# Quantised 3x3 convolution and mixture of experts: gate products of images 1 to 3 on VectorE straight from the PSUM bank, GpSimd only sums

## The chip, the cores and the metric

The kernel runs on the 8 cores of one Trainium2 chip, four of the 32 images on each core. The metric is the device time of the slowest core in microseconds. Engines: PE is TensorE, DVE is VectorE, ACT is ScalarE, POOL is GpSimd, SP is the queue that issues DMAs. Each engine works through its own instructions in order and waits on semaphores.

## The reference, cut to what matters

```python
# x: (32, 64, 56, 56)
ws = mean(abs(w)); dqw = clip(round(w / ws), -1, 1) * ws
xs = 127 / max(abs(x), axis=(0, 2, 3)); dqx = clip(round(x * xs), -128, 127) / xs
x = conv3x3(dqx, dqw) + bias                      # 64 -> 64 channels, padding 1

xn = group_norm(x, 32 groups) * scale + bias      # 2 channels per group, per image
t = xn as tokens of 64 channels                   # 56*56 tokens per image
top2 of softmax(t @ Wg) over 8 experts, renormalised to sum 1 -> gates
g = t @ w1[e] + b1[e]; u = t @ w3[e] + b3[e]      # 64 -> 128, each of the 8 experts
ye[e] = (silu(g) * u) @ w2[e] + b2[e]             # 128 -> 64
out = x + sum over e of gates[e] * ye[e] + the same block with the shared weights
```

All eight experts are computed for every token; the gate of an expert that is not among the top two is zero.

## The kernel before

Rows of an image are split by parity over the two halves of the 128 partitions, so an image is `[128, 1568]`, and it is worked in four tiles of 392 columns. A first phase (to about 90 us) reads all 32 images on every core for the channel maxima of the quantisation; then come the convolutions of images 0 and 1, the group norm of image 0, and the four bodies, one per image `p`. A body is 36 steps `k`: steps 0 to 3 are the shared expert (`e` = 0) on tiles 0 to 3, steps 4 to 35 are eight routed experts on tile 0, then on tile 1, and so on.

In a step PE runs `up_g` and `up_u` (L1259, L1275: eight matmuls at L1255 into two of three PSUM slots), ACT runs `silu` (L697), DVE runs `hidden` (L1025, the product of `u` plus bias and the silu), and PE runs `down` of an earlier step (L1294, into one of two PSUM banks `ye`). `up_g(k)` waits for `hidden(k-2)`. To step 13 of image 0 one down is done in each step; from step 14 on (BATCH_FROM) the downs of steps k-3 and k-2 stand together in each odd step k, so that PE works in pairs of steps. The last two downs of an image stand behind its body. After them comes the convolution of image p+2 (only in bodies 0 and 1).

Each down result is then evicted by ACT with bias `b2` into a ring of 12 SBUF tiles (`expert_out`, L709), and multiplied by the gate row: `mix` on DVE (L1049) or `gate` on POOL (L542). POOL adds every product to `acc` (L553). For a shared step `mix` adds the eviction and the residual `x1` into `acc` (L1038). In images 1 to 3 POOL does 14, 14 and 12 of the 32 routed products, in image 0 four. The last four steps of image 3 are multiplied and added on DVE (L1058).

Beside the steps of image p, image p+1 is prepared, one operation at a time at steps given by constants (`AT_...` for bodies 1 and 2, `FIRST_...` for body 0): `stats` (L895), mean and variance through PE and ACT, `rstd` on POOL (L520), `apply` (L929, the normalised image `xn` on DVE), `t_high` (L623, ACT, the rounded token), `t_low` (L939, DVE, its remainder), `route` (L1189, router matmuls), `logits` (L1199), `top2` (L953, twelve small DVE operations), `exp` (L526, POOL, four parts), `gates` (L982, eight small DVE operations), `gate_rows` (L1210, PE, copied by ACT at L591). In `top` (L948) DVE waits for the semaphore of the small operation that it has just issued before anything else.

The gate rows then go through DRAM: SP stores them (L446), waits for that (L487, L473), and loads them broadcast to all partitions (L452, two DMAs of 784 KB for each tile, two tile buffers). SP's order at the end of an image: `store_gates(p+1)`, `store(p, 2)` (L459, the finished tile 2), wait, `load_gates` tile 0, `store(p, 3)`, `load_gates` tile 1. A shared mix writes `acc[t]` and so waits for the `store` of the image before (`stored[t]`). `gate_rows(p+1)` stands between the two last downs of image p, before most of the convolution.

## Time and profile before

| | |
|---|---|
| median of 3 runs | 512.67 us (512.29 to 514.17) |
| the profiled execution | 512.1 us, span of its slowest core (core 4) 510.6 us |
| spans of the 8 cores | 505.6 to 510.6 us |
| PE, DVE, ACT, POOL busy | 78%, 70%, 50%, 44% of the span |

The shares are means over the span, with the load phase (PE idle to 76 us) in them; read stage by stage, PE is close to full in the bodies. An instruction's duration includes a part that overlaps the next one on the same engine, so the distance of two starts says more than a duration.

### The profile page before, as it was taken

Reading aid. Unit: us, or ns where it says so; the run is one execution under the profiler, and the core shown is the slowest. Engines: PE = TensorE matmul, PEld = TensorE weight load, DVE = VectorE, ACT = ScalarE, POOL = GpSimd, SP = SyncE. Lnnn points to the kernel's source line nnn. Section 1 sums busy time; section 2 is a strip of 40 time slices with the busy share of each in tenths; the row PEclk is TensorE's granted clock in tenths of the full one; section 3 lists DMA queues with packets and bytes.
Section 4 is the critical chain, followed back from the end, with each engine's and each line's share of the span. In section 5 each row is a group of like instructions: output and inputs, shape, how many; then the busy total and the mean of one; then the engine's idle time right before and its main releaser. Section 6 shows DMA issues by size and latency. Waiting matters only on the chain.

```text
span 510.6 us, 8271 instructions; the slowest of 8 cores (505.6 to 510.6 us)
## 1 busy us (share of the span) xinstructions
PE 399.2 (78%) x2102; PEld 291.7 (57%) x2102; DVE 356.6 (70%) x476; ACT 257.2 (50%) x360; POOL 226.5 (44%) x213
## 2 busy tenths in 40 slices
PE   0000003997999987899999999999999989999994
PEld 0000003995667554678767675876767647777662
DVE  2668968656687688875896878269867785555655
ACT  0010000554585554636786665367766655666663
POOL 6000000040140369682277587703955964276564
PEclk9999999997999999999999999999999999999999
DMA  7899899330003817619205350480062308306410
GB/s 216 286 337 320 284 294 322 129 104 1 1 1 88 174 47 160 142 41 234 83 3 126 84 140 0 112 182 1 1 143 79 65 24 198 72 1 143 124 37 16
DMA packets 12844, 61.46 MB, mean 120 GB/s; under 512 B 2816, under 2 KB 5504, under 8 KB 10624
## 3 DMA queue, kind: packets, MB, share of 16 engines
q1 hardware_dynamic: 10992, 59.01, 42.7%
q10 hardware_dynamic: 1808, 1.93, 1.3%
q8 instruction: 19, 0.31, 0.3%
q14 instruction: 25, 0.20, 0.2%
HBM read 54.91 MB, written 3.61 MB: 115 GB/s over the span
## 4 chain that ended last, share of the span: by engine, by line
PE 50%; DVE 16%; DMA 15%; issue 10%; ACT 4%; POOL 3%; DVEq 1%; SPq 1%; POOLq 0%; ACTq 0%
PE slot L1255 28%; PE ye L1294 14%; DMA amring<-in_x 12%; PE slot L1120 6%; DVE h L1025 4%; DVE amall L771 3%; ACT s L697 2%; DMA amring<-gates_d 2%; POOL acc L553 2%; DVE prod L1049 2%; POOL ew L526 1%; DVE mstage L1025 1%; PE ye L1189 1%; DVE tokb L939 1%; DVE st L895 0%
## 5 line engine op out<-in xcount | busy, mean ns | idle before, releaser
L1255 PE MATMUL slot<-toka,mw 128*128 128x392 f32 x576 | 208.9, 363 | 16.6 <-DVE h L1025 9.4
L1255 PE MATMUL slot<-tokb,mw 128*128 128x392 f32 x576 | 197.6, 343 | 0.0
L697 ACT ACTIVATE s<-slot,b_sb 128x784 f32<-128x784 f32 x144 | 131.4, 914 | 69.5 <-PE slot L1255 68.9
L1025 DVE SCALAR_TENSOR_TENSOR h<-slot,b_sb,s 128x784 f32<-128x784 f32 x108 | 111.5, 1032 | 75.6 <-ACT s L697 65.5
L1255 PEld LDWEIGHTS slot<-toka,mw 128*128 128x128 f32 x576 | 109.2, 190 | 69.1 <-issue 65.9
L553 POOL TENSOR_TENSOR acc<-acc,prod 128x392 f32<-128x392 f32 x80 | 85.3, 1066 | 117.9 <-DVE prod L1049 114.4
L1255 PEld LDWEIGHTS slot<-tokb,mw 128*128 128x128 f32 x576 | 109.8, 191 | 0.0
L1294 PE MATMUL ye<-h,w_sb 128*64 128x392 f32 x432 | 88.4, 513 | 0.9 <-DVE h L1025 0.7
L709 ACT ACTIVATE yes<-ye,b_sb 128x392 f32<-128x392 f32 x108 | 63.2, 587 | 39.0 <-PE ye L1294 35.3
L771 DVE TENSOR_REDUCE amall<-amring 128x1 f32<-128x1568 f32 x28 | 49.5, 1784 | 18.5 <-DMA amring<-in_x 18.0
L553 POOL TENSOR_TENSOR acc<-acc,pprod 128x392 f32<-128x392 f32 x44 | 48.7, 1107 | 9.0 <-POOL pprod L542 9.0
L514 POOL TENSOR_TENSOR mw<-mstage,mw 128x256 fp32r<-128x256 f32 x9 | 6.3, 739 | 91.9 <-ACT mw L671 91.9
L1025 DVE SCALAR_TENSOR_TENSOR mstage<-slot,b_sb,s 128x784 f32<-128x784 f32 x36 | 37.2, 1032 | 13.8 <-ACT s L697 9.7
L1294 PEld LDWEIGHTS ye<-h,w_sb 128*64 128x64 f32 x432 | 24.5, 136 | 33.4 <-issue 33.4
L1049 DVE TENSOR_TENSOR prod<-yes,amring 128x392 f32<-128x392 f32 x60 | 36.2, 613 | 6.4 <-DMA amring<-gates_d 2.7
L1223 PE MATMUL ye<-half_sb 128*128 128x128 f32 x68 | 9.8, 313 | 39.1 <-DVE amall L771 38.9
L1218 PE MATMUL ye<-wsum,half_sb 128*128 128x1 f32 x2 | 0.6, 346 | 45.1 <-DVE wsum L791 45.1
L542 POOL TENSOR_TENSOR pprod<-yes,amring 128x392 f32<-128x392 f32 x32 | 35.3, 1103 | 0.0
L634 ACT ACTIVATE q_own<-qtmp,magic_sb 128x784 fp32r<-128x784 f32 x6 | 5.6, 949 | 55.0 <-DVE qtmp L847 55.0
L1223 PEld LDWEIGHTS ye<-half_sb 128*128 128x128 f32 x68 | 9.5, 227 | 39.4 <-issue 39.4
L709 ACT ACTIVATE mstage<-ye,b_sb 128x392 f32<-128x392 f32 x36 | 21.1, 587 | 20.1 <-PE ye L1294 18.5
L1294 PE MATMUL ye<-mstage,w_sb 128*64 128x392 f32 x144 | 30.6, 503 | 0.8 <-ACT gT L591 0.8
(112 smaller groups left out, 355.9 us busy)
## 6 DMA issues: line engine op xcount, KB each, us to landing
amring<-gates_d SPq DMA_DIRECT2D x32, 784.0 KB, 9.8
amring<-in_x SPq DMA_DIRECT2D x29, 784.0 KB, 8.0
out<-acc SPq DMA_DIRECT2D x16, 196.0 KB, 2.1
xin<-in_x SPq DMA_DIRECT2D x3, 784.0 KB, 7.6
q_oth<-q_own SPq DMA_DIRECT2D x6, 391.5 KB, 5.3
amring<-in_x SPq DMA_DIRECT2D x3, 392.0 KB, 5.7
mstage<-in_w ACTq DMA_DIRECT2D x1, 1152.0 KB, 6.2
amring<-in_x SPq DMA_DIRECT2D x2, 196.0 KB, 5.6
```

The source lines that it names most:

```text
L514: pool.tensor_tensor(mw[:, e, :, 1, :], mstage[:, e], mw[:, e, :, 0, :].bitcast(F32), ALU.subtract).then_inc(mw_low, 1)
L542: pool.tensor_tensor(pprod[:], ye_sb[k % YE_RING][:], gb[t % 2][:, e - 1, :], ALU.mult).then_inc(mixed_p, 1)
L553: pool.tensor_tensor(acc[t][:], acc[t][:], product(p, k)[:], ALU.add).then_inc(acc_done, 1)
L697: act.activation(s_sb[k % 2][:], g_slot(k)[:, :, 0:TN], ACT.Silu, bias=b13_sb[:, expert_of(k), 0:1]).then_inc(s_done, 1)
L709: act.activation(ye_sb[k % YE_RING][:], ye[k % 2][:, 0:TN], ACT.Identity, bias=b2_sb[:, expert_of(k):expert_of(k) + 1]).then_inc(ye_read, 1)
L771: dve.tensor_reduce(amall[:, 0, i * AM_RING + j + 1:i * AM_RING + j + 2], amring[:, j, :], AX.X, ALU.max, apply_absolute_value=True).then_ ...
L1025: dve.scalar_tensor_tensor(h_sb[k % H_RING][:], u_slot(k)[:, :, 0:TN], b13_sb[:, expert_of(k), 1:2], s_sb[k % 2][:], ALU.add, ALU.mult).th ...
L1049: dve.tensor_tensor(product(p, k)[:], ye_sb[k % YE_RING][:], gb[t % 2][:, e - 1, :], ALU.mult).then_inc(mixed_v, 1)
L1120: ins = pe.matmul(conv_out[t], cw[:, k, hl, dx].rearrange("p a c -> p (a c)"), (q_own, q_oth)[k][n % 2][:, t * TR:(t + 1) * TR, dx:dx + W] ...
L1223: pe.matmul(ye[0][:, 0:P], half_sb[:], half_sb[:], start=True, stop=True)
L1255: ins = pe.matmul(out[:, a, 0:TN], mw[:, expert_of(k), w, part, :], tok[par][a][:, tokens(k)], start=start, stop=not start)
L1294: ins = pe.matmul(ye[k % 2][a * C:(a + 1) * C, 0:TN], w2_sb[:, expert_of(k), :], h_sb[k % H_RING][:, a, :], start=True, stop=True)
```

## The change

Products. In images 1 to 3 nothing of `ye` is evicted by ACT any more. `mix_direct` on DVE reads the PSUM bank, adds `b2` and multiplies by the gate row (or adds bias and residual, for a shared step) in one instruction, with its place right behind the downs, at odd steps. PE's wait for a free bank is then on that product. POOL only adds. In image 0 ACT still evicts; POOL multiplies 8 products there instead of 4.

Carried downs. The last two downs of image p move to step 1 of image p+1 (those of image 3 stay behind its body). `gate_rows(p+1)` moves from the end of image p to step 0 of image p+1; in image 0 it moves from step 13 to 12. SP's `store_gates` moves behind `store(p, 2)`.

Normalisation. The shift `gnb - mean * gain` is computed once for an image (`affine`); ACT makes `t_high` and (images 2 and 3) `xn` from `x1` with scale and bias operands, `t_low` loses its bias and is a plain subtraction.

Gates. `exp` on POOL becomes one tanh on ACT; den, reciprocal and product become two small DVE operations. The small operations wait before, not behind, themselves.

Start of image 0. Only tokens of tiles 0 and 1 are made ahead of the body, those of tiles 2 and 3 in its steps 0 and 1; the stats of image 1 move from before the first step into steps 3 and 4. Constants of most steps shift by one to three.

```diff
-AT_AGGR, AT_MEAN, AT_DEV, AT_VAR, AT_RSTD, AT_APPLY = 1, 4, 5, 6, 6, (7, 9)
-AT_HIGH, AT_LOW = (8, 10, 12, 14), (9, 11, 13, 15)
-AT_QUANT, AT_ROUND, AT_ROUTE, AT_LOGITS = (17, 21), (18, 22), 16, 18
-AT_TOP, AT_EXP = (19, 19, 19, 21, 21, 22, 23, 23, 24, 25, 25, 26), 25
-AT_GATES = 30, 31, 31, 31, 32, 33, 33, 33
-FIRST_ROUTE, FIRST_LOGITS = 2, 3
-FIRST_TOP, FIRST_GATES, FIRST_GT = (3, 3, 4, 4, 5, 5, 6, 6, 7, 7, 8, 8), (9, 9, 10, 10, 10, 11, 11, 11), 13
-FIRST_APPLY, FIRST_HIGH, FIRST_LOW = (7, 8), (8, 9, 10, 11), (9, 10, 11, 12)
-FIRST_SHARED, FIRST_MIX, FIRST_EXP = 13, 17, 17
+AT_STATS, AT_AGGR, AT_MEAN, AT_DEV, AT_VAR, AT_RSTD, AT_AFFINE, AT_APPLY = (0, 1, 1, 2), 3, 4, 5, 6, 6, 8, (10, 12)
+AT_HIGH, AT_LOW = (10, 12, 14, 14), (13, 13, 15, 17)
+AT_QUANT, AT_ROUND, AT_ROUTE, AT_LOGITS = (19, 19), (20, 22), 18, 20
+AT_TOP, AT_TANH = (21, 21, 21, 23, 23, 23, 25, 25, 25, 27, 27, 27), 26
+AT_GATES = 29, 29, 29, 31, 31, 31, 33
+FIRST_ROUTE, FIRST_LOGITS = 3, 4
+FIRST_TOP, FIRST_TANH, FIRST_GATES, FIRST_GT = (5, 5, 5, 6, 6, 6, 7, 7, 8, 8, 8, 9), 8, (9, 9, 10, 10, 10, 11, 11), 12
+FIRST_STATS, FIRST_AGGR, FIRST_MEAN, FIRST_DEV, FIRST_VAR, FIRST_AFFINE, FIRST_APPLY = (3, 3, 4, 4), 5, 6, 7, 8, 10, (11, 12)
+FIRST_HIGH, FIRST_LOW = (11, 11, 12, 12), (12, 13, 14, 15)
+FIRST_SHARED, FIRST_MIX = 12, 17
+EARLY_TOKENS = 2
@@ mix_at
-    at = k + LAG
-    if p == 0:
-        at = FIRST_SHARED + k // 2 if k < TILES else max(k + LAG, FIRST_MIX + (k - TILES) * SLOPE // 8)
-    return at
+    if k < TILES:
+        return FIRST_SHARED + k
+    return min(max(k + LAG, FIRST_MIX + (k - TILES) * 11 // 16), STEPS + 2)
@@ downs
+    return [(p, m) if m >= 0 else (p - 1, m + STEPS) for m in (k - 3, k - 2)]
@@ on_pool
-    return k in POOL_STEPS and not in_tail(p, k) and (p or expert_of(k) == E)
+    return p == 0 and k >= TILES and expert_of(k) % 4 == 0
+def direct(p, k):
+    return p > 0 and not on_pool(p, k)
+        def wait_bank(engine, kk):
+            p, k = divmod(kk, STEPS)
+            if direct(p, k):
+                engine.wait_ge(mixed_v, mix_count(p, k))
+            else:
+                engine.wait_ge(ye_read, evict_count(p, k))
@@ sync body
+                store(p, 2)
                 if prep:
                     store_gates(p + 1, 1 - par)
-                store(p, 2)
@@ scalar
             def t_high(n, par, j, a):
-                act.wait_ge(xn_done, xn_parts(n, (j + 1) * tiles))
-                act.activation(tok[par][a][half, part], xn[half, part], ACT.Identity, bias=gnb_sb[half, 0:1]
+                act.wait_ge(affine_done, n + 1)
+                act.activation(tok[par][a][half, part], x1[par][half, part], ACT.Identity,
+                               scale=gain[half, 0:1], bias=shift_sb[half, 0:1]).then_inc(th_done, 1)
+            def tanh(n):
+                act.wait_ge(dl_done, n + 1)
+                act.activation(ew[:], dl[:], ACT.Tanh, scale=0.5).then_inc(ew_done, 1)
@@ scalar, before the body
-            t_high(0, 0, 1, 0)
+            for a in range(2):
+                t_high(0, 0, 1, a)
             evac(1, 1, 2)
-            t_high(0, 0, 1, 1)
             evac(1, 1, 3)
-            for t in range(2, TILES):
-                for a in range(2):
-                    t_high(0, 0, t, a)
@@ vector
-                dve.scalar_tensor_tensor(tok[par][a][(1 - a) * C:(2 - a) * C, part], xn[half, part],
-                                         gnb_sb[half, 0:1], tok[par][a][half, part].bitcast(F32),
-                                         ALU.add, ALU.subtract).then_inc(tl_done, 1)
+                dve.tensor_tensor(tok[par][a][(1 - a) * C:(2 - a) * C, part], xn[half, part],
+                                  tok[par][a][half, part].bitcast(F32), ALU.subtract).then_inc(tl_done, 1)
-                    top(n, 1, dve.tensor_tensor(eq[:], lg[:], over_e(m1), ALU.is_equal))
+                    after(n, 1)
+                    dve.tensor_tensor(eq[:], lg[:], over_e(m1), ALU.is_equal).then_inc(top_link, 1)
+            def mix_direct(p, par, k):
+                kk, t, e = STEPS * p + k, tile_of(k), expert_of(k)
+                dve.wait_ge(y_done, kk + 1)
+                if e == 0:
+                    dve.wait_ge(stored[t], 16 * p)
+                    dve.scalar_tensor_tensor(acc[t][:], ye[k % 2][:, 0:TN], b2_sb[:, 0:1],
+                                             x1[par][:, t * TN:(t + 1) * TN], ALU.add, ALU.add
+                                             ).then_inc(mixed_v, 1)
+                else:
+                    dve.wait_ge(gb_in[t % 2], 64 * p + 32 * (t // 2 + 1))
+                    if added_before(p, k, PROD_RING):
+                        dve.wait_ge(acc_done, added_before(p, k, PROD_RING))
+                    dve.scalar_tensor_tensor(product(p, k)[:], ye[k % 2][:, 0:TN], b2_sb[:, e:e + 1],
+                                             gb[t % 2][:, e - 1, :], ALU.add, ALU.mult).then_inc(mixed_v, 1)
@@ tensor
             def aux_free(n, what):
-                    pe.wait_ge(ye_read, STEPS * p + k - 2)
+                    wait_bank(pe, STEPS * p + k - 3)
@@ tensor body
+                    if k == (0 if p else FIRST_GT):
+                        gate_rows(p)
                 if ahead:
-                    conv(p + 2, [0])
-                down(p, STEPS - 2, STEPS)
-                if prep:
-                    gate_rows(n)
-                if ahead:
-                    conv(p + 2, [1])
-                down(p, STEPS - 1, STEPS + 1)
-                if ahead:
-                    conv(p + 2, [2, 3])
+                    conv(p + 2, range(TILES))
+                if not prep:
+                    for m in (STEPS - 2, STEPS - 1):
+                        down(p, m, (p, STEPS))
```

## Rows read from the trace of the kernel before

**Rows 1.** Windows, core 4: length, busy PE, PEld, DVE, ACT, POOL, clock, DMA
```profile
113.80:219.70 105.90, 92.72 (x470) 63.67 (x469) 80.68 (x124) 62.23 (x88) 41.71 (x35) 0.97 0.32 74
...
231.40:318.20 86.80, 84.07 (x445) 59.83 (x443) 68.46 (x89) 58.65 (x81) 50.48 (x44) 1.00 0.40 94
...
330.00:415.90 85.90, 83.85 (x443) 59.83 (x441) 64.17 (x85) 57.02 (x78) 48.11 (x42) 1.00 0.32 75
415.90:420.30 4.40, 2.86 (x19) 1.02 (x17) 3.87 (x5) 1.81 (x4) 3.07 (x3) 0.89 0.07 16
420.30:502.10 81.80, 81.75 (x425) 58.73 (x424) 45.60 (x56) 52.71 (x70) 44.71 (x45) 0.99 0.39 92
...
120.00:124.00 4.00, 3.18 (x10) 2.76 (x12) 2.40 (x5) 0.92 (x1) 0.00 (x0) 0.50 0.00 0
```

**Rows 2.** Chain that ended last: start us, us, what; one pair of steps in image 3
```profile
455.19 1.47 PE ye L1294 x8
456.66 3.09 PE slot L1255 x16
```

**Rows 3.** Timelines of ACT and PE, start of image 0: start us, us, instruction [idle, releaser]
```profile
117.42 0.91 ACT L697 ACTIVATE s<-slot,b_sb 128x784 f32<-128x784 f32 x1
...
118.48 0.42 PE L1255 MATMUL slot<-toka,mw 128*128 128x392 f32 x1 [2.20 <-ACT s L697]
```

**Rows 4.** Timeline of DVE, image 0: hidden of steps 0, 5, 14 and 35, first products
```profile
119.65 1.02 DVE L1025 SCALAR_TENSOR_TENSOR h<-slot,b_sb,s 128x784 f32<-128x784 f32 x1
...
134.91 1.03 DVE L1025 SCALAR_TENSOR_TENSOR h<-slot,b_sb,s 128x784 f32<-128x784 f32 x1 [0.76 <-ACT s L697]
...
159.33 1.03 DVE L1025 SCALAR_TENSOR_TENSOR h<-slot,b_sb,s 128x784 f32<-128x784 f32 x1
...
170.47 1.04 DVE L1049 TENSOR_TENSOR prod<-yes,amring 128x392 f32<-128x392 f32 x2 [2.68 <-DMA amring<-gates_d]
...
219.27 1.03 DVE L1025 SCALAR_TENSOR_TENSOR mstage<-slot,b_sb,s 128x784 f32<-128x784 f32 x1
```

**Rows 5.** Instructions by tile: min/median/max ns of one, first and last start
```profile
L1025 DVE SCALAR_TENSOR_TENSOR h<-slot,b_sb,s x108: 1019/1034/1037, 119.7 to 499.7; 128x784 f32<-128x784 f32 x108
...
L1049 DVE TENSOR_TENSOR prod<-yes,amring x60: 550/558/1422, 170.5 to 502.3; 128x392 f32<-128x392 f32 x60
...
L939 DVE SCALAR_TENSOR_TENSOR toka<-xn,gnb_sb,toka x10: 619/1028/1907, 111.1 to 361.4; 64x784 fp32r<-64x784 f32 x6, 64x392 fp32r<-64x392 f32 x4
```

**Rows 6.** Timeline of DVE: a small operation, and the wait for it
```profile
181.15 0.41 DVE L964 TENSOR_REDUCE mx<-eq 98x32 f32<-98x256 f32 x1
181.87 0.90 DVE L1049 TENSOR_TENSOR prod<-mstage,amring 128x392 f32<-128x392 f32 x1 [0.31 <-DVE mx L964]
```

**Rows 7.** Timelines of PE and SP, gate rows of images 0 and 3
```profile
155.51 0.26 PE L1210 MATMUL ye<-ident_r,gt_hi 98*64 98x98 f32 x1
...
417.52 0.26 PE L1210 MATMUL ye<-ident_r,gt_hi 98*64 98x98 f32 x1
...
427.50 0.34 SPq L459 DMA_DIRECT2D out<-acc  x1
```

**Rows 8.** DMA issues in windows at 421.5 and 427.5: count, KB each, us to landing
```profile
amring<-gates_d SPq DMA_DIRECT2D x1, 784.0 KB, 10.5
...
out<-acc SPq DMA_DIRECT2D x1, 196.0 KB, 6.1
```

**Rows 9.** Timeline of PE, from image 2 to image 3, and a route
```profile
269.44 0.42 PE L1189 MATMUL ye<-toka,wg_r 128*128 128x392 f32 x1 [0.62 <-DVE tokb L939]
...
416.71 0.88 PE L1294 MATMUL ye<-h,w_sb 128*64 128x392 f32 x4 [0.71 <-DVE h L1025]
...
419.02 1.32 PE L1294 MATMUL ye<-mstage,w_sb 128*64 128x392 f32 x4 [0.84 <-ACT gT L591]
```

**Rows 10.** Timeline of DVE, the tail
```profile
505.15 0.57 DVE L1058 TENSOR_TENSOR acc<-acc,prod 128x392 f32<-128x392 f32 x1 [0.97 <-POOL acc L553]
```

**Rows 11.** Groups of instructions by line: busy us, mean ns, idle before
```profile
L647 ACT ACT_TABLE_LOAD x1 | 1.3, 1283 | 36.2 <-DMA rev_sb<-in_rev 36.2
```

More of the change, by code:

```diff
@@ L137, in downs @@
 def downs(p, k):
-    if batched(p, k):
-        return [m for m in (k - 3, k - 2) if m >= 0] if k % 2 else []
-    return [k - 2] if k >= 2 else []
-POOL_STEPS = [k for k in range(STEPS)
-              if k >= TILES and expert_of(k) % 2 == 0 and not AT_EXP <= k + LAG < AT_EXP + EXP_PARTS]
+    if not batched(p, k):
+        return [(p, k - 2)] if k >= 2 else []
+    if k % 2 == 0:
+        return []
+    return [(p, m) if m >= 0 else (p - 1, m + STEPS) for m in (k - 3, k - 2)]
 V_TAIL = 4
@@ L166, in mix_count, with evict_count @@
     return (POOL_MIXES if on_pool(p, k) else V_MIXES).index((p, k)) + 1
+EVICTED = [(p, k) for p in range(N_IMG) for k in range(STEPS) if not direct(p, k)]
+def evict_count(p, k):
+    return EVICTED.index((p, k)) + 1
 def added(p, k):
@@ L530, in _ @@
             std(1)
-            for j in range(EXP_PARTS):
-                exp(0, j)
             def gate(p, k):
@@ L716, in body @@
                 if prep and p:
-                    act.wait_ge(mixed_v, sum(q < p for q, _ in V_MIXES))
+                    act.wait_ge(mixed_v, mix_count(p - 1, TILES - 1))
                     for t in range(TILES):
@@ L722, in body @@
                     silu(p, k)
+                    if p == 0 and k + EARLY_TOKENS < TILES:
+                        for a in range(2):
+                            t_high(0, par, k + EARLY_TOKENS, a)
                     if not batched(p, k):
-                        for m in downs(p, k):
-                            expert_out(p, m)
+                        for q, m in downs(p, k):
+                            if not direct(q, m):
+                                expert_out(q, m)
                     if p == 0 and k == FIRST_ROUTE:
@@ L739, in body @@
                         logits(n)
-                    if prep and k in at_high:
-                        t_high(n, npar, at_high.index(k) // 2, at_high.index(k) % 2)
+                    if prep and k == AT_TANH:
+                        tanh(n)
+                    for j in range(NH):
+                        if prep and p and AT_APPLY[j] == k:
+                            xn_all(n, npar, j)
+                    for i in range(2 * NH):
+                        if prep and at_high[i] == k:
+                            t_high(n, npar, i // 2, i % 2)
                     if ahead and k in AT_ROUND:
@@ L1008, in _ @@
             deviation(0)
-            apply(0, 0, 0, first=True)
+            affine(0)
+            apply(0, 0, 0)
+            for a in range(2):
+                t_low(0, 0, 0, a)
             for t in range(1, TILES):
-                apply(0, 0, t, first=True)
+                apply(0, 0, t)
+            for t in range(1, EARLY_TOKENS):
                 for a in range(2):
-                    t_low(0, 0, t - 1, a)
-            for a in range(2):
-                t_low(0, 0, TILES - 1, a)
+                    t_low(0, 0, t, a)
             def hidden(p, k):
@@ L1302, in body @@
                     up_u(p, k, par, prep)
-                    for m in downs(p, k):
-                        down(p, m, k)
+                    for q, m in downs(p, k):
+                        down(q, m, (p, k))
                     if p == 0 and k == FIRST_ROUTE:
```

222 lines of the change are left out of this document (127 added, 95 removed).

## The prediction

> **What bounds the kernel now.** I read the table of windows first. Image 3 is full in its window, the one from 420.30 [rows 1]: PE is busy for 81.75 of 81.80 us. The chain of waits shows its period, 3.09 us of ups and 1.47 of downs for a pair of steps, 4.56 us [rows 2]; 18 pairs make 82.1. So 0.77 us is four matmuls of an up, 0.74 one down, and 2.28 a step. Bodies 1 and 2, without convolution, take 86.8 and 85.9 us. Their PE work is 72 ups at 0.77 and 34 downs at 0.74, 80.6 us, with route (eight matmuls, 1.5), logits and the two small ones (about 1.2 together, estimated from that) 83.3: some 3.5 and 2.6 us of waits. Image 0 takes 105.9 us with 92.7 of PE and 80.7 of DVE. Between images 2 and 3 stands a gap, in the window from 415.90 [rows 1, 9], and 8.5 us follow behind the last pair.
>
> Where image 0 loses its time stands in the timelines [rows 3, 4]. The first silu starts at 117.42, behind the `t_high` of all tiles; PE waits 2.20 us for it, and from 120 to 124 the granted clock is 0.50, the level of 1.2 GHz instead of 2.4 [rows 1]. Steps 5 to 13 take 159.33 - 134.91 = 24.4 us on DVE. Then DVE waits for the gate rows until 170.47, and takes 48.8 us more to the hidden of step 35.
>
> **DVE's prices.** Hidden (784 columns) has 1034 ns and about 0.95 from start to start; a chained small operation costs 0.41 and a wait of 0.31 [rows 5, 6]. `t_low` at 392 and 784 columns (619 and 1028 ns) gives 0.41 us for 392 columns of such an instruction, so `mix_direct` costs 1034 - 409 = 626 ns, 0.54 from start to start. Its bounds are 0.55, the shortest old product, and 1.42, the longest [rows 5]. I take 0.63, as hidden is the same form (one input from PSUM, one from SBUF), and its 108 stay within 1019 to 1037 ns whatever POOL does. The old product with both inputs in SBUF is the one that stretches to 1422. The Trainium skill (SBUF — State Buffer, section Who interferes with whom) says that a VectorE instruction with at most one SBUF input does not contend with GpSimd and one with two does. By that rule the products of images 1 to 3 leave the contention, while `t_low`, still with two SBUF inputs, stays in it; without it they would stretch like the old ones.
>
> **Image 0, steps 0 to 5.** Four `t_high` (0.62 to 0.65 each) leave ACT's queue ahead of the first silu, three stats leave DVE's ahead of the first hidden. Silu 0 comes at 114.9 in place of 117.42, hidden 0 at 116 in place of 119.65. PE: ups 0 and 1 end at 116.9; up 2 waits for tile 2's tokens, now behind silu 0 and hidden 0, to 118.3; two ups and a down to 120.5; step 3 with down and route to 124.3; step 4 with logits to 127.1; hidden 5 at 128.7 against 134.91. That is -6.2, half of it the wait and the low clock. If the 1.3 us at up 2 still lower the clock, 2 us of that are lost.
>
> **Steps 5 to 13.** DVE sets the pace: my sum of its old work there (9 hiddens 8.6, 8 small operations of top2 5.3, gates 4.5, four `t_low` 4.1, `apply` 1.3, gain 0.4) is 24.2, measured 24.4. The new one is 24.8: all twelve of top2 (4.7, and eight waits 2.5), gates 3.1, `affine`, deviation and aggregate 1.6, `apply` 1.3, two `t_low` 2.1, shared mixes 1.0. Hidden 14 at about 153.7. Gates are ready at 147.6, `gate_rows` of step 12 starts near 148.5; from there to the first product it was 170.47 - 155.51 = 15.0 [rows 4, 7], so products begin at 163.5. DVE arrives at 161.7 and waits 1.8, within PE's slack. -7.0 so far.
>
> **To the end of image 0.** Of the 48.8 us, one product (0.6) goes, and waiting before instead of behind the small operations hides about 11 of 17 waits of 0.31 (3.4). POOL's pow, which holds up DVE's small operations, is a tanh on ACT. That leaves 44.2. PE's own 18.5 steps, route and logits are 44.4; I take 45. -3.8, together -10.8. PE then does the convolution as before; last downs and gate rows are only moved. ACT gets `xn` and loses all evictions of images 1 to 3; I cost both at nothing, since it is busy for 59 of 87 us.
>
> **Images 1 and 2.** DVE has two hiddens and two products in a pair, 3.0 of 4.56 us. The preparation adds about 19 us (stats 1.9, `t_low` 4.1, 19 small ones with few waits 9.9, quant 1.3 to 2.8, the rest), together 73 of 85. Hidden may start 2.0 us late before PE's next-but-one up waits. Most clusters fit; at steps 13 to 17 four `t_low` make DVE 1 to 2 us late, and route waits about 1.2 (now 0.62 [rows 9]).
>
> A new wait comes at the start of each image. Call T0 the first up. Gate rows are on PE at T0+1.5 and their second load lands 14.6 us later (417.52 to about 421.5 + 10.5 [rows 7, 8]), T0+16.1. The store of tile 3 stands behind these loads on SP; it landed at 427.50 + 6.1 = 433.6, about 1.5 behind such a pair, so T0+17.6. The shared mix of tile 3, now at step 5, needs it at T0+14.5 (six ups, four downs, gate rows, two downs). DVE waits 1.6 to 3.1 us with hidden 6 behind it, just absorbed. But the variance matmul needs that mix's bank at T0+15.9, and PE waits about 1.9. The first routed product wants its rows at T0+18.5, 2.4 us after they land. So new waits are 1.9 + 1.2 and some 0.5 small ones, 3.6 in each image: image 1 +0.1, image 2 +1.0. Bounds of this pair of terms: 2.5 us better (no wait for the store) to 6 worse. Image 3 has no variance: +0.3.
>
> **Image 2 to 3, and the tail.** The waits of 0.71 and 0.84 us between the last downs go, and PE does not fall to the low clock for the next ups: the window of 4.40 us holds 2.2 of work, and 1.2 more were lost behind it. -3.4. In the tail, DVE waits 0.97 for POOL [rows 10], and an ACT eviction (about 0.6) lies between down and product; both go, a semaphore wait or two comes: -1.2.
>
> **Sum.** -10.8 + 0.1 + 1.0 - 3.4 + 0.3 - 1.2 = -14.0. Against the profiled execution (512.1, of it 510.6 span) that is 498.1; the median of the runs is 0.6 above, so 498.6.
>
> **Rivals.**
> Slower: DVE becomes the bound of images 1 and 2 through the price of `mix_direct`. With m from start to start DVE needs 34.2 + 19 + 36m for the 85 us of PE. It decides from m = 0.88; at 1.08 the whole gain is gone; at 1.16 it costs 2 x 10 us, 518.5. For it speaks only that reading PSUM with a multiply by a broadcast-loaded row has no row of its own.
> Half the gain: image 0 keeps its pace behind the gate rows, or the store of tile 3 lands 3 us later still and blocks hidden, twice or three times. For it speaks how little room there is: DVE full to 94% there, 2 us of slack at each start. 506.
> Table: the trace has one table load of 1283 ns for all of ACT's functions, Silu and Identity among them [rows 11]. If tanh is outside of it, each of the four costs two loads, 2.6 us, of which about 0.5 is hidden before an up waits for a silu: +8.4, 506.5. The Trainium skill (ScalarE: Activation LUTs, section Table sets) lists tanh with exp and with sigmoid, and gives about 2.66 us for every switch of set. By that price it would be 5.3 us a tanh, +19, and the change slower; against it speaks only that one load serves every function so far.
> More: images 1 and 2 shed their waits and image 0 stays on PE: 5 us better, 492.
>
> **How the numbers follow.** Forecast (494 to 503) 0.55, half gain 0.20, more 0.12, DVE bound 0.09, table 0.04. The range takes in forecast, half gain and more: 489 to 509. Half a per cent (2.6 us) is about what a measurement of this kernel can tell from no change. Faster by more than that: the first three but for a tail of 0.05, and half of the table's, 0.84; within it 0.06; slower 0.10.
>
> **What would show it.** Right: a first silu near 115, no stretch of granted clock 0.50 at 120 to 124, first product of image 0 near 163.5, hidden 35 near 208.5, `mix_direct` at 0.63 whatever POOL does, no gap between images 2 and 3, a wait of DVE for a DMA at step 5 of images 1 to 3 and of PE at the variance. Wrong: products of 1 us or more, more than one table load, a DVE timeline without gaps through images 1 and 2, hidden waiting behind a gate load.

## The result, and the profile after

The changed kernel takes 506.91 us, median of 4 runs (506.39 to 508.19); before took 512.7 beside it. The ratio is 0.9886, 95% interval 0.9859 to 0.9912: faster by 5.8 us, where 14.0 were forecast. The profiled execution has a span of 505.2 us on its slowest core, core 3. In single executions of six of the kernels below, the cores of one die ran at a lower granted clock (0.84 to 0.96) and the time was 5 to 9% longer; they shift the medians given there by at most 0.5 us, and are in no ratio and no trace.

The load phase ahead of the first convolution matmul differs by core and by execution (91.3 to 97.1 us in these two profiles). So stages are compared behind that matmul; "body" is the time from it to the end, as mean of the 8 cores, from the start times in the trace. A mark is the start of a `hidden`. Downs and gate rows of an image now stand behind the first mark of the next one (2.1 us of PE: 1.5 and 0.6), which the forecast's column includes.

| us behind the first convolution matmul | before | after | difference | forecast |
|---|---|---|---|---|
| image 0, hidden 0 | 24.68 | 21.20 | -3.5 | -3.7 |
| image 0, hidden 5 | 39.69 | 35.29 | -4.4 | -6.2 |
| image 0, first product (profiled core) | 75.51 | 68.63 | -6.9 | -7.0 |
| image 0, hidden 35 | 123.60 | 113.57 | -10.0 | -10.8 |
| image 1, hidden 0 | 137.58 | 124.08 | -13.5 | -12.9 |
| image 2, hidden 0 | 236.02 | 225.96 | -10.1 | -12.8 |
| image 3, hidden 0 | 327.05 | 318.54 | -8.5 | -15.2 |
| end (body) | 414.18 | 405.87 | -8.3 | -14.0 |

At the start of image 1 the change is 0.6 us ahead of the forecast. Then 3.3 us go missing in image 1 and 4.0 in image 2; image 3 and the tail are 1.0 better than forecast. Body gives -8.3; of the rest to the median, 1.4 is the load phase (mean 93.60 before, 95.04 after, 93.91 in a second profile of the same kernel), and the metric takes the slowest core, whose body was 2.2 us above the mean here, 1.4 before.

The table of windows, core 3, with the columns of [rows 1]; each window but the last two runs from the first up matmul of an image to the end of its last:

```profile
115.90:209.30 93.40, 87.51 (x464) 61.69 (x464) 77.33 (x118) 62.88 (x90) 35.60 (x31) 1.00 0.36 84
220.40:311.90 91.50, 86.21 (x455) 61.88 (x455) 74.79 (x104) 43.49 (x53) 36.26 (x34) 0.98 0.41 99
322.20:414.20 92.00, 86.00 (x455) 62.27 (x456) 71.74 (x101) 40.74 (x49) 32.88 (x31) 0.98 0.35 81
415.60:496.60 81.00, 81.00 (x436) 58.17 (x436) 55.38 (x72) 33.16 (x37) 33.11 (x32) 1.00 0.40 92
120.00:124.00 4.00, 3.20 (x16) 2.37 (x17) 3.74 (x5) 3.03 (x5) 0.00 (x0) 1.00 0.00 0
414.20:415.60 1.40, 1.40 (x9) 0.42 (x9) 1.10 (x2) 0.34 (x1) 0.16 (x1) 1.00 0.00 0
```

Image 3 is full, the granted clock at the start of image 0 is 1.00 in place of 0.50, and the gap between images 2 and 3 is closed: 1.40 us, in all of which PE is busy, where [rows 1] had 4.40. Images 1 and 2 stand out: 91.5 and 92.0 us, of which PE idles 5.3 and 6.0.

The start of image 0, timelines of ACT and DVE, answering to [rows 3, 4] (the first convolution matmul is at 97.13 here, at 94.96 there):

```profile
117.03 0.92 ACT L720 ACTIVATE s<-slot,b_sb 128x784 f32<-128x784 f32 x1
...
118.33 1.03 DVE L1088 SCALAR_TENSOR_TENSOR h<-slot,b_sb,s 128x784 f32<-128x784 f32 x1 [1.54 <-ACT s L720]
...
132.41 1.03 DVE L1088 SCALAR_TENSOR_TENSOR h<-slot,b_sb,s 128x784 f32<-128x784 f32 x1 [1.15 <-ACT s L720]
...
165.76 1.04 DVE L1112 TENSOR_TENSOR prod<-yes,amring 128x392 f32<-128x392 f32 x2 [0.80 <-DMA amring<-gates_d]
```

Prices, the views by tile and by line, as in [rows 5, 11] (ns minimum/median/maximum; the last line has busy us and mean ns):

```profile
L1133 DVE SCALAR_TENSOR_TENSOR prod<-ye,b_sb,amring x96: 607/617/626, 241.7 to 501.5; 128x392 f32<-128x392 f32 x96
L984 DVE TENSOR_TENSOR tokb<-xn,tokb x10: 562/970/1682, 113.7 to 370.6; 64x784 fp32r<-64x784 f32 x6, 64x392 fp32r<-64x392 f32 x4
L1027 DVE TENSOR_TENSOR eq<-lg,m x4: 417/1068/1248, 140.9 to 394.9; 98x256 f32<-98x256 f32 x4
L1012 DVE TENSOR_REDUCE mx<-eq x4: 400/404/408, 135.8 to 388.4; 98x32 f32<-98x256 f32 x4
...
L673 ACT ACT_TABLE_LOAD x1 | 1.3, 1283 | 35.5 <-DMA rev_sb<-in_rev 35.5
```

`mix_direct` took 617 ns, forecast 626, and never more than 626. One table load serves tanh too. But `t_low`, 970 ns when alone, goes to 1682, and operations of top2 with two SBUF inputs go from 417 to 1248, while the reduce, with one, stays at 400 to 408. For `t_low` that is not new: in images 1 and 2 its eight instructions took 1.03 to 1.91 us before, 1.43 in the mean (core 4), and 1.38 to 1.68, in the mean 1.51, after (core 3).

Where image 1 stalls, timeline of DVE:

```profile
256.80 1.15 DVE L1133 SCALAR_TENSOR_TENSOR prod<-ye,b_sb,amring 128x392 f32<-128x392 f32 x2
257.98 1.50 DVE L984 TENSOR_TENSOR toka<-xn,toka 64x784 fp32r<-64x784 f32 x1
259.51 1.68 DVE L984 TENSOR_TENSOR tokb<-xn,tokb 64x784 fp32r<-64x784 f32 x1
261.22 1.03 DVE L1088 SCALAR_TENSOR_TENSOR h<-slot,b_sb,s 128x784 f32<-128x784 f32 x1
```

And of PE:

```profile
262.40 0.41 PE L1349 MATMUL slot<-toka,mw 128*128 128x392 f32 x1 [2.24 <-DVE h L1088]
...
270.92 0.42 PE L1283 MATMUL ye<-toka,wg_r 128*128 128x392 f32 x1 [0.82 <-DVE tokb L984]
```

At step 13 DVE has two products and behind them two `t_low`, 1.50 and 1.68 us long, ahead of the hidden of step 14: 4.4 us from the first product to that hidden, and PE waits 2.24 us for it. A second loss follows from such waits. Windows of core 3, behind this one and, in image 2, behind the route's wait of 1.9 us:

```profile
264.00:267.00 3.00, 3.00 (x11) 2.52 (x11) 2.73 (x4) 1.34 (x2) 2.46 (x2) 0.50 0.96 201
373.50:376.50 3.00, 3.00 (x11) 3.00 (x10) 0.00 (x0) 1.13 (x2) 0.00 (x0) 0.50 0.00 0
```

PE is busy, but the granted clock is 0.50, for 3.4 us in each image (image 1 on seven of the eight cores, image 2 on all). By an estimate from these rows, half of that time, 1.7 us, is lost in each image. Before, neither image had such a stretch ahead of its last downs.

At step 5 stands the shared mix of tile 3; timeline of DVE, then of PE with the variance matmul:

```profile
237.41 0.63 DVE L1122 SCALAR_TENSOR_TENSOR acc<-ye,b_sb,x 128x392 f32<-128x392 f32 x1 [1.12 <-DMA out<-acc]
```

```profile
238.28 0.35 PE L1273 MATMUL ye<-dev,group_sb 128*128 128x1 f32 x2 [1.43 <-DVE acc L1122]
```

This is the new wait that was forecast, somewhat shorter: 1.12 us for DVE (forecast 1.6 to 3.1), 1.43 for PE (forecast 1.9). And a small operation behind a pair of products takes 1.07 us, where the same line takes 411 ns at least:

```profile
281.89 1.15 DVE L1133 SCALAR_TENSOR_TENSOR prod<-ye,b_sb,amring 128x392 f32<-128x392 f32 x2
282.96 1.07 DVE L1009 TENSOR_TENSOR eq<-eq,rev_sb 98x256 f32<-98x256 f32 x1
```

### The profile page after: what moved, and what is told of

The parts are those of the page before. It is cut to its first block, busy times and chain, and to the rows that moved or that the text cites. A ratio compares the mean times of both kernels' runs of the same rounds, so it can differ in the third digit from the quotient of the medians.

```text
span 505.2 us, 7932 instructions; the slowest of 8 cores (497.5 to 505.2 us)
## 1 busy us (share of the span) xinstructions
PE 394.5 (78%) x2102; PEld 292.1 (58%) x2102; DVE 368.4 (73%) x508; ACT 201.8 (40%) x260; POOL 161.4 (32%) x160
## 4 chain that ended last, share of the span: by engine, by line
PE 57%; DMA 15%; DVE 10%; issue 8%; ACT 5%; POOL 3%; DVEq 1%; SPq 0%; ACTq 0%; POOLq 0%
PE slot L1349 33%; PE ye L1388 15%; DMA amring<-in_x 13%; PE slot L1214 6%; POOL acc L565 2%; DMA out<-acc 2%; ACT s L720 2%; DVE amall L808 2%; DVE h L1088 2%; PE ye L1283 1%; DVE prod L1133 1%; POOL pprod L554 1%; ACT tokb L633 1%; DVE tokb L984 1%; DVE amall L853 1%
## 5 line engine op out<-in xcount | busy, mean ns | idle before, releaser
L565 POOL TENSOR_TENSOR acc<-acc,prod 128x392 f32<-128x392 f32 x116 | 126.6, 1092 | 191.4 <-DVE prod L1133 141.7
L1133 DVE SCALAR_TENSOR_TENSOR prod<-ye,b_sb,amring 128x392 f32<-128x392 f32 x96 | 55.4, 617 | 0.2
L1214 PE MATMUL slot<-q_own,cw 128*128 128x392 f32 x96 | 20.1, 351 | 1.1 <-DVE h L1088 0.7
L733 ACT ACTIVATE yes<-ye,b_sb 128x392 f32<-128x392 f32 x27 | 15.9, 588 | 11.4 <-PE ye L1388 10.4
L1214 PE MATMUL slot<-q_oth,cw 128*128 128x392 f32 x96 | 19.3, 346 | 0.0
```

Of the source, the lines that this page charges most:

```text
L565: pool.tensor_tensor(acc[t][:], acc[t][:], product(p, k)[:], ALU.add).then_inc(acc_done, 1)
L733: act.activation(ye_sb[k % YE_RING][:], ye[k % 2][:, 0:TN], ACT.Identity, bias=b2_sb[:, expert_of(k):expert_of(k) + 1]).then_inc(ye_read, 1)
L1133: dve.scalar_tensor_tensor(product(p, k)[:], ye[k % 2][:, 0:TN], b2_sb[:, e:e + 1], gb[t % 2][:, e - 1, :], ALU.add, ALU.mult).then_inc(mi ...
L1214: ins = pe.matmul(conv_out[t], cw[:, k, hl, dx].rearrange("p a c -> p (a c)"), (q_own, q_oth)[k][n % 2][:, t * TR:(t + 1) * TR, dx:dx + W] ...
```

## The experiments

Ratios are against before on the same chip, with their 95% interval; body and stages are means of 8 cores. Image 1 is from its hidden 0 to that of image 2; "3+" is from hidden 0 of image 3 to the end. The two profiles of after differ by 0.3 us in body and by up to 0.8 in one image, so smaller differences than these say nothing by themselves. The time can move by more than the body, as it holds the load phase and goes by the slowest core. The fences show the central lines of an edit.

| kernel | us | ratio | body | image 1 | image 2 | 3+ |
|---|---|---|---|---|---|---|
| before | 512.7 | 1 | 414.18 | 98.44 | 91.03 | 87.12 |
| after | 506.91 | 0.9886 (0.9859 to 0.9912) | 405.87 | 101.88 | 92.58 | 87.33 |
| after again | 506.43 | 0.9899 (0.9863 to 0.9935) | 406.15 | 102.23 | 91.81 | 87.48 |
| narrow adds | 499.27 | 0.9742 (0.9715 to 0.9769) | 399.46 | 99.06 | 88.94 | 87.35 |
| `t_low` even | 501.17 | 0.9796 (0.9772 to 0.9819) | 402.67 | 100.26 | 90.83 | 87.44 |
| second accumulator | 501.34 | 0.9799 (0.9780 to 0.9817) | 404.58 | 101.38 | 91.39 | 87.36 |
| products back | 492.19 | 0.9616 (0.9599 to 0.9633) | 395.93 | 95.81 | 86.53 | 88.96 |
| evicted, all DVE | 494.37 | 0.9646 (0.9629 to 0.9662) | 396.75 | 96.78 | 87.39 | 88.38 |
| direct, POOL's 14 | 496.42 | 0.9687 (0.9670 to 0.9704) | 397.56 | 98.21 | 87.89 | 87.43 |
| direct in image 3 | 493.62 | 0.9628 (0.9602 to 0.9654) | 395.77 | 95.82 | 86.51 | 88.70 |
| direct, mended | 499.26 | 0.9762 (0.9736 to 0.9789) | 401.15 | 98.96 | 90.21 | 87.32 |
| waits behind | 498.33 | 0.9754 (0.9733 to 0.9774) | 401.85 | 97.68 | 88.12 | 89.00 |
| old start | 495.69 | 0.9698 (0.9681 to 0.9715) | 397.79 | 95.83 | 86.51 | 88.97 |
| evicted, spread | 489.26 | 0.9573 (0.9555 to 0.9591) | 392.64 | 94.43 | 85.03 | 88.97 |
| direct, spread | 499.35 | 0.9769 (0.9740 to 0.9798) | 400.53 | 99.79 | 88.86 | 87.45 |
| and second accumulator | 495.65 | 0.9707 (0.9670 to 0.9744) | 398.58 | 98.68 | 88.59 | 87.36 |
| and narrow adds | 494.59 | 0.9658 (0.9626 to 0.9689) | 396.99 | 97.35 | 88.06 | 87.34 |
| evicted all DVE, spread | 490.12 | 0.9584 (0.9548 to 0.9619) | 392.03 | 94.43 | 85.05 | 88.38 |

**Narrow adds.** POOL's adds of images 1 and 2 touch 8 of 392 columns, so most of the sum of these images is left out.

```diff
+part = slice(0, 8) if p in (1, 2) else slice(0, TN)
-pool.tensor_tensor(acc[t][:], acc[t][:], product(p, k)[:], ALU.add
+pool.tensor_tensor(acc[t][:, part], acc[t][:, part], product(p, k)[:, part], ALU.add
```

> The changed kernel with POOL's sums of images 1 and 2 done on 8 of 392 columns (so most of the sum of these two images is left out); every instruction, wait and place stays. Theory A, contention: the PE waits at steps 13 to 19 of images 1 and 2 (about 6 us in each, steps 15, 17 and 18 of the changed kernel's trace) exist because t_low and the small operations with two SBUF inputs stand right behind the products, that is when POOL adds. Then t_low falls from 1.43 to 1.68 us to about 0.97, the small ones behind products from 1.07 to 0.42, hidden 14 is 2 us late and not 3.7, and the time falls by 6 to 9 us to 498 to 501. Theory B, DVE has too much work in these steps whatever POOL does: t_low stays above 1.3 or hidden 14 stays 3 us late, and the time falls by less than 2 us.

Body 6.5 us shorter than the mean of the two profiles of after, time 499.3: as theory A said. In images 1 and 2 a `t_low` took 0.97 in place of 1.52 us, the small operations 0.41 in place of 0.78. POOL's add beside them carries a good part; with the pile at step 13 standing, image 1 stays 0.6 us above before.

**`t_low` in even steps.**

```diff
-AT_HIGH, AT_LOW = (10, 12, 14, 14), (13, 13, 15, 17)
+AT_HIGH, AT_LOW = (10, 12, 14, 14), (12, 14, 16, 16)
```

> The changed kernel with the four t_low at steps 12, 14, 16, 16 instead of 13, 13, 15, 17: at even steps no product stands ahead of them and POOL has finished its two adds. Same work, same waits. Theory A: each t_low takes 0.97 us, hidden 14 is on time, the waits of PE at steps 15 and 17 go (2.3 and 1.4 us in image 1) and route waits less than 0.5: 3 to 4 us in each of two images, 499 to 501. Theory B (too much DVE work in 12 to 18): the waits move to step 17 and 18, gain under 2 us.

The `t_low` stayed at 1.53 us, where theory A had 0.97, so these steps aren't free of POOL's adds, but the body fell by 3.3. The wait moved: PE's timeline has, at the route of image 1,

```profile
259.89 0.42 PE L1283 MATMUL ye<-toka,wg_r 128*128 128x392 f32 x1 [2.31 <-DVE prod L1133]
```

The releaser is a product, not a token: the first sign of what the last runs settle.

**Second accumulator** for tile 3 (odd images use `ye_sb[0]`), so that its shared mix needn't wait for the store of the image before:

```diff
-dve.wait_ge(stored[t], 16 * p)
+if t < TILES - 1 or p > 1:
+    dve.wait_ge(stored[t], 16 * (p - 1 if t == TILES - 1 else p))
```

> The changed kernel with a second accumulator for tile 3 (in a ring tile that is idle after image 0), so the shared product of tile 3 no longer waits for the store of the image before, which stands behind the gate loads. My theory: DVE's wait of 1.1 us at step 5 and PE's wait of 1.4 to 1.8 us at the variance matmul go in images 1 and 2, 3 us in all, 503.5 to 504.5. Rival: they are slack that comes back at the cluster of steps 13 to 18, no change (506 to 507.5).

The wait for the store is worth 1.4 us of body, half of the 3 expected. The median fell by more, 5.1 to 5.6 us: the slowest core's body is 2.5 to 3.0 us shorter (405.5, for 408.0 and 408.5 in the two profiles of after), and the rest lies ahead of the body or varies from run to run.

**Products back.** All of the change stays but the products of images 1 to 3: evicted by ACT, multiplied four steps later, 14 and 12 of them again on POOL.

```diff
-    return p > 0 and not on_pool(p, k)
+    return False
```

> The changed kernel with the products of images 1 to 3 as they were before the change: ACT evicts every down, POOL takes 14, 14 and 12 products, DVE the rest four steps behind. All the rest of the change stays (carried downs, start and small operations of image 0, normalisation by ACT, tanh). It prices the direct products alone. My theory: they do not pay in images 1 and 2 (PE waits 3 us more there than this version, as DVE and its place behind the downs are the tight part), so this version is faster than the changed kernel, 502 to 505. Rival: the direct products carry the gain, and this version is slower, 509 to 512.

The direction was expected, the size was not (502 to 505). All of the change but its title takes 3.8% off before, 20 us; with the direct products 1.1% is left. In body they cost 10.1 us, with `t_low` where the change puts it.

**After again** is the changed kernel once more, beside the next three.

> The changed kernel once more, unchanged, beside the others on this chip. Its first time was 506.9 with the first convolution at 95.0 us (mean of the cores), where the four variants had it at 92.9 to 93.3. If the late start of that profile is the run and not the kernel, it now starts near 93.2 and takes 502 to 504; if it belongs to the kernel, 506 to 508.

The first convolution started 1.1 us earlier (93.91 for 95.04), and the time stayed at 506.4, within the range named for the kernel itself: the late start of the first profile does not explain the small gain.

**Evicted, all on DVE**: the line above, and POOL multiplies nothing, so that DVE has as many products as in after.

> Images 1 to 3 evicted by ACT and multiplied four steps behind, as in e4, but every product on DVE and none on POOL, as in the changed kernel. DVE has the changed kernel's work, only the place behind the downs and the hold of the PSUM bank are gone. Theory L (load of DVE): what costs the changed kernel its 12 us in images 1 and 2 is DVE's 14 more products, so this version is as slow, 500 to 504. Theory H (place and hold): it is the pair of products right behind the downs, with POOL's sums behind them and the bank waiting, so this version is near e4, 492 to 495.

**Direct, POOL's 14**: DVE's products direct, POOL multiplies its old share from evictions.

```diff
+    return k >= TILES and expert_of(k) % 2 == 0 and not 21 <= k < 25 and not in_tail(p, k)
```

> The changed kernel with POOL's 14, 14 and 12 products of before (evicted by ACT), all other products of images 1 to 3 direct from the bank behind the downs. Theory L: DVE has e4's load, so near e4, 492 to 495. Theory H: it keeps most of the changed kernel's time, 498 to 503.

DVE's load alone is not it: with the same 32 products in an image the evicted form is 9.4 us faster (396.75 against 406.15), as theory H said. Nor is the direct form alone: with 14 fewer of them on DVE it costs 1.6 over products back, and its time of 496.4 lies between what the two theories named. The cost comes from many direct products together. Part of it is the granted clock: products back and the evicted kernel have no stretch of 0.50 in images 1 and 2 on any core, where after has the two above, by the same estimate some 3 us of body.

**Direct in image 3 only**, evicted in images 1 and 2:

```diff
-    return False
+    return p == N_IMG - 1
```

> e4 with direct products in image 3 alone, where DVE has nothing to prepare and the body is bound by PE either way. From the body means (image 3 and tail 88.96 in e4, 87.33 in the changed kernel) it should be 1.6 us below e4, 490.6. Rival: the mixes of image 2 carried into image 3's first steps collide with its direct ones, no gain over e4 (492).

Image 3 came to 88.70, 0.26 us below products back and within what two profiles of a kernel differ by; the time, 493.6, shows no gain, as the rival said. The kernels that are direct in all three images have 87.3 to 87.5 there, 1.5 less than products back; why image 3 alone doesn't get that wasn't tried.

**Direct, mended**: `t_low` in even steps, second accumulator, and small operations always ahead of the products.

```diff
-                    if behind_mix == (i == ops[-1]):
+                    if not behind_mix:
```

> The changed kernel with its direct products kept and three places mended: t_low at steps 12, 14, 16, 16 (e2), a second accumulator for tile 3 (e3), and every small operation of top2 and gates ahead of the products of its step instead of the last one behind them, where POOL adds. If the cost of the direct products is what stands behind them (piled t_low, stretched small operations, the store), this comes to the sum of the parts, body mean of core 406.2 - 3.4 - 1.5 - 2 = 399, time 497 to 499. If it is the bank that DVE holds, the small operations now make the products late and it stays at 401 to 403, time 500 to 502.

2 us short of its sum, in the range of body that was named for the bank (401 to 403). The small operations took 0.41 us, `t_low` stayed at 1.53, and step 18 of image 1 took 5.9 us, for 4.9 in after: two `t_low` now stood at step 16, ahead of hidden 17 and its two products, and PE's timeline has the route wait for these:

```profile
265.70 0.42 PE L1288 MATMUL ye<-toka,wg_r 128*128 128x392 f32 x1 [2.33 <-DVE prod L1138]
```

**Waits behind, old start.** On top of products back: each small operation is again followed by the wait for itself; or all tokens of image 0 are again made ahead of its body.

```diff
-                    after(n, 0)
+                    dve.wait_ge(top_link, TOP_LINKS * n + 1)
```

```diff
-EARLY_TOKENS = 2
+EARLY_TOKENS = 4
```

> e4 (products of images 1 to 3 evicted) with the waits of the small operations of top2 and gates behind each of them again, as before the change, their steps unchanged. I priced their move at 3.4 us in the second half of image 0 and counted it as nothing in images 1 and 2. Expected: image 0 longer by 3 to 6 us (its two sets of small operations), images 1 and 2 by less than 1 each, time 495.5 to 499. Rival: PE's slack takes it, no change (492 to 493.5).

> e4 with the start of image 0 as before the change: tokens of all four tiles made ahead of the first silu and the first hidden. Priced at 4.4 us from the traces (hidden 5 of image 0 at 35.3 instead of 39.7 us behind the first convolution), part of it the granted clock falling to 0.50 at 120 to 124. Expected: hidden 5 later by 3 to 4.5 us, and, since DVE sets the pace to step 14 whatever the start, all of it kept to the end, 495 to 497. Rival: the wait for the gate loads of image 0 absorbs half, 493.5 to 494.5.

The waits cost 5.9 us: 2.4 in image 0, 1.9 and 1.6 in images 1 and 2. The time is within what was expected, its parts are not: image 0 less than 3, images 1 and 2 more than 1 each. One of them, in DVE's timeline, with a hidden behind it:

```profile
183.28 1.03 DVE L1090 SCALAR_TENSOR_TENSOR h<-slot,b_sb,s 128x784 f32<-128x784 f32 x1 [0.31 <-DVE lg L1020]
```

The tokens' part of the new start (the stats of image 1 stay moved in this run) gives 2.6 us at hidden 0, 2.3 at hidden 5, where 3 to 4.5 were expected, and 1.9 at the end.

**Evicted, spread**: on products back, one `t_low` to a step, and POOL multiplies in steps 21 to 24 as well.

```diff
-AT_HIGH, AT_LOW = (10, 12, 14, 14), (13, 13, 15, 17)
+AT_HIGH, AT_LOW = (10, 12, 14, 14), (12, 13, 15, 16)
```

> e4 with one t_low in each of steps 12, 13, 15, 16 and POOL's share of the products also in steps 21 to 24 (free since its pow is a tanh on ACT). e4's PE waits 0.75 us at step 15 and 0.75 at the route in images 1 and 2, so up to 1.5 us in each are to be had: 489.5 to 491.5. Rival: POOL's added products lengthen DVE's two-input operations and it stays at 492 to 493.

489.26 us, 4.3% below before where the change as made is 1.1% below: the best kernel found, though the all-DVE one below (490.12, body 0.6 us shorter) can't be told from it. Images 1 and 2 are 1.4 and 1.5 us shorter than with products back, and the table of waits shows none on PE from 212 to 300 us.

**Direct, spread; and second accumulator; evicted all DVE, spread.** The same places of `t_low` on after, then with the accumulator above, then on the evicted kernel with all products on DVE.

> The changed kernel, direct products and all, with its four t_low of images 1 and 2 in steps 12, 13, 15 and 16 instead of 13, 13, 15 and 17, one to a step and each behind the pair of products that the step has, or beside none. The same move gave 3.3 us of body (from the first convolution matmul to the end, mean of the cores) where no product was direct. Theory P (the pile of two t_low behind two products at step 13, and the store of tile 3, carry most of what is lost in images 1 and 2, direct products in themselves little): body 402.5 from 406, step 15 of PE below 4 us from 5.4, and steps 18 and 19 keep their wait. Theory D (the place of the direct products, right ahead of GpSimd's add and in DVE's queue between hidden and preparation, is what costs, wherever t_low stands): 404.5 to 406, and the waits only move to steps 16 to 19.

> As the one before, and a second accumulator for tile 3, so that the shared product of tile 3 doesn't wait for its store. Theory P: body 394 to 397, within 2 us of the kernel with evicted products all on DVE and the same four places of t_low, since both known waits are gone. Theory D: 399 or more, with step 18 of PE above 4.5 us in images 1 and 2.

> Products evicted by ACT and multiplied by DVE 4 steps behind, all of them on DVE (as many DVE products as with direct ones), with t_low in steps 12, 13, 15 and 16. It was 396.7 with the old places. Theory P: 395 to 396, since in this kernel the pile cost little already (step 15 took 4.26 us, steps 18 and 19 4.3 and 3.3). Theory D says the same of this kernel, and differs in the gap to the direct one: 1 to 2 us by P, 4 or more by D.

**And narrow adds**, the first edit on top of the mended direct kernel (again most of the sum of images 1 and 2 is left out):

> The mended direct kernel (t_low in steps 12, 13, 15 and 16, second accumulator for tile 3; body 398.6) with GpSimd's adds of images 1 and 2 narrowed to 8 columns, so that it leaves out most of the sum of these two images. Everything else, the place of the direct products, their number and their waits, stays. Theory C (what direct products still cost against evicted ones, 6.6 us of body, is that GpSimd's add of 1 us runs right beside the operation of DVE that follows the product): 392 to 393.5, level with the evicted kernel's 392.0, small operations at 0.41 us and t_low at 0.97, step 18 of PE at 3.0. Theory H (it is that a direct product holds the PSUM bank and comes in pairs, 1.15 us ahead of whatever follows on DVE): 396 or more, with durations as short, but steps 15 to 19 and 27 to 31 still longer than in the evicted kernel.

The spread gave 5.5 us in the direct kernel, more than either side had. Part of it is the granted clock: no core has the stretch of 0.50 behind steps 15 or 18 any more (three have one near step 7 of image 1). In the evicted kernel the spread gave 4.7 (396.75 to 392.03, where both theories had 395 to 396). So most of what the pile of `t_low` costs has nothing to do with direct products. The accumulator gave 1.9, to a body of 398.6 between theory P's 397 and theory D's 399. Then 6.6 us remained between direct and evicted, as theory D said. Of these POOL's adds were 1.6, and 5.0 stayed, as theory H said: 2.9 in image 1 and 3.0 in image 2, less 1.0 that the direct products gain in image 3 and the tail. (Narrow adds were not run on the evicted kernel; the table of waits shows none on its PE from 212 to 300 us that they could take away.) Lengths of PE's steps in image 1 (from first up to first up, mean of cores) show where:

| step | after | spread | + accumulator | + narrow adds | evicted all DVE, spread |
|---|---|---|---|---|---|
| 4 (mean) | 2.28 | 2.26 | 2.24 | 2.25 | 1.67 |
| 6 (variance) | 2.91 | 2.98 | 2.14 | 2.13 | 1.68 |
| 15 | 5.38 | 3.67 | 3.67 | 3.13 | 3.07 |
| 18 (route) | 4.86 | 4.87 | 4.87 | 4.86 | 2.98 |
| 27 to 31 | 12.77 | 12.76 | 13.15 | 12.39 | 12.09 |

Every auxiliary matmul writes into one of the two `ye` banks, and so waits for the product that reads the last down there. The direct kernel with narrow adds, timeline of DVE, then of PE:

```profile
254.34 0.97 DVE L989 TENSOR_TENSOR tokb<-xn,tokb 64x784 fp32r<-64x784 f32 x1
255.34 1.03 DVE L1093 SCALAR_TENSOR_TENSOR h<-slot,b_sb,s 128x784 f32<-128x784 f32 x1
256.29 1.15 DVE L1139 SCALAR_TENSOR_TENSOR prod<-ye,b_sb,amring 128x392 f32<-128x392 f32 x2
```

```profile
257.80 0.42 PE L1289 MATMUL ye<-toka,wg_r 128*128 128x392 f32 x1 [1.69 <-DVE prod L1139]
```

And the evicted one with all products on DVE, the same two views:

```profile
256.27 0.97 DVE L985 TENSOR_TENSOR tokb<-xn,tokb 64x784 fp32r<-64x784 f32 x1
257.27 1.03 DVE L1089 SCALAR_TENSOR_TENSOR h<-slot,b_sb,s 128x784 f32<-128x784 f32 x1
258.22 0.56 DVE L1113 TENSOR_TENSOR prod<-yes,amring 128x392 f32<-128x392 f32 x1
```

```profile
257.96 0.34 PE L1284 MATMUL ye<-toka,wg_r 128*128 128x392 f32 x1
```

In the first, the token is ready at 255.3, but the route starts at 257.80, behind hidden 17 and both products. In the second DVE is as late: hidden 17 starts 0.84 us behind the first up of step 18 (256.43), in the first 0.89 us (254.45). Yet the route doesn't wait, since ACT has emptied the bank. Steps 4, 6 and 18 make 0.6 + 0.4 + 1.9 = 2.9 us, as much as the difference of image 1 (97.35 to 94.43); in image 2 the same steps make 0.1 + 0.5 + 1.9 of 3.0. That the held bank is the cause of these 5 us is read from the traces and, for the variance, from the second accumulator; putting the route where no pair of products stands ahead of it, or a third bank for it, wasn't tried.

## Why the prediction was right and wrong

**Right, by its steps.** The start (-3.5 at hidden 0 for -3.7, no stretch at the lower clock), the first product (-6.9 for -7.0, behind the gate load by 0.80 us), the end of image 0 (-10.0 for -10.8), the price of `mix_direct` (617 ns for 626, stretched by nothing), the closed gap of images 2 and 3, the store of tile 3 as a new wait at step 5 with the variance behind it (1.43 us on PE for 1.9), one table load. The rivals "DVE bound" and "table" needed a product above 0.88 us and a second load; neither was there. "Half the gain" named 506 and 506.9 came, but by luck, through another mechanism: image 0 did not keep its pace, and the second accumulator shows the store at 1.4 us, not two or three blocks of 3.

**Hidden 5** was 1.8 us less early than forecast. The wait at up 2 came (1.62 us, for 1.3) and did not lower the clock, and up 2 was 0.3 us late; the ups, downs, route and logits from there to hidden 5 took 11.6 us where the forecast had 10.4. It cost little: the first product came as forecast, since the gate rows' way through DRAM set it.

**The step that failed** is in images 1 and 2: "Most clusters fit; at steps 13 to 17 four `t_low` make DVE 1 to 2 us late, and route waits about 1.2". They were to have 3.6 us of waits each; against the evicted spread kernels, which have none on PE there, after lost 7.5 in each. Hidden 14 of image 1 was 3.6 us late, not 1 to 2 (5.95 us behind the first up of its step, 2.32 before, means of the cores). DVE's total was right, 73 us forecast and 74.8 and 71.7 in the windows; what failed is where its work stands. About 1.7 of the 7.5 us is the granted clock of 0.50 behind the long waits, for which these images' terms had nothing. Three things were mis-sized:

- `t_low` was priced at 1.03 us each, from a row of [rows 5] whose own maximum is 1907. The row takes in those of image 0, none above 1.04 us; in images 1 and 2 the kernel before already took 1.43 in the mean, and the prediction itself says that `t_low` stays in the contention. Two of them at step 13 took 3.2 us, behind two products, and hidden 14 was late by more than the 2.0 us of slack that the prediction gives. Spreading them gave 5.5 us.
- The small operations were priced at 0.41. The change puts seven of an image right behind a pair of products, at the moment when POOL starts to add them: six took 1.01 to 1.07 us, the cast of the gates 0.87 for 0.29. The whole of the contention was worth 6.5 us with the pile in place and 1.6 with pile and store mended: it costs where DVE is already late. The Trainium skill (SBUF — State Buffer, section Who interferes with whom) was used to clear the products, but its rule, that a VectorE instruction with two SBUF inputs contends with a GpSimd instruction that reads SBUF, bears on those that stand behind them; the trace agrees, by these 1.07 for 0.41 us.
- The bank. The prediction let the variance wait for a bank through the store, 1.9 us, but charged the route only for its tokens. A direct product stands in DVE's queue behind whatever is late, and mean, variance and route wait with it for the bank: 1.69 us at the route with everything else mended. That ACT loses all evictions was costed at nothing; this was true of ACT, but its eviction had also been what freed the bank early.

With the pile and the store mended, the direct kernel has 98.7 and 88.6 us in images 1 and 2, where the forecast came to 98.5 and 88.6. That is partly chance: it no longer has the store's wait, which the forecast counted (1.9 in each image), and has waits for banks (2.9), which it did not.

**Small terms.** The store's wait was counted with 1.9 us in each image; taking it away gave 1.4 in all on after, 1.9 with the pile mended. In the end of image 0, 48.8 - 0.6 - 3.4 is 44.8, where the prediction has 44.2; its term goes by 45. Waiting before instead of behind the small operations was counted with 3.4 us in image 0 and nothing elsewhere; it gave 2.4 there and 3.5 in images 1 and 2. The start was to give 6.2 us at hidden 5; the whole change gave 4.4, the tokens' part alone 2.3 there and 1.9 at the end. Image 3 with the tail was to give 0.9 and gave 1.9. The Trainium skill (ScalarE: Activation LUTs, section Table sets) lists tanh with exp and with sigmoid, from which the prediction estimated switches at each tanh, about 19 us in all; the trace has one load of 1283 ns for Silu and tanh together, so the measurement decides against that here.

## What to carry to other kernels

Before an eviction by an idle engine is folded into a busy one's instruction, list who else waits for that bank: here the eviction's worth lay in its early release, not in its work. Price an operation at the place where it will stand, next to which add, behind which pair, not by the median of its rows; and where two long operations meet a queue with 2 us of slack, separate them before anything else is judged: here that alone was worth 4.7 to 5.5 us. An edit with several parts can hide a good kernel: all but the named part took 3.8% off here, with it 1.1% was left.

## What the runs showed of the hardware that was not expected

How far a DVE instruction with two SBUF inputs stretches beside one POOL add of 1.03 us: `t_low` 0.97 to 1.68 us, an operation on 98x256 from 0.41 to 1.07. Operations with one SBUF input (the reduce, 400 to 408 ns) and with PSUM and SBUF (617 ns, 607 to 626) didn't move. Stretched were also two with a single SBUF input: the cast of the gates (0.29 to 0.87) and the quantisation's TENSOR_SCALAR of 784 columns, 607 ns at least and 1400 at most in after. Two of the latter behind a pair of products took 2.53 us in the direct kernel with spread and accumulator, 1.16 with narrow adds on top (timelines of DVE, image 1):

```profile
268.70 2.53 DVE L888 TENSOR_SCALAR qtmp<-xin,xs 128x784 f32<-128x784 f32 x2
```

```profile
263.44 1.16 DVE L889 TENSOR_SCALAR qtmp<-xin,xs 128x784 f32<-128x784 f32 x2
```

The same section of the Trainium skill says that casts and tensor_scalar can enter a mode that uses both ports, and contend with GpSimd in it; the two lines agree, though no trace names the mode. The prediction gave the rule for one SBUF input without this exception.
